# Loading the second image's last tile between the stores of the third output tile, in an attention and convolution kernel

**Profile.** The page is one execution under the profiler, slowest core; times in us unless marked ns, Lnnn a source line. Parts: engine busy times, 40 slices in busy tenths (PEclk is TensorE's granted clock), DMA queues, the critical chain, the costliest instruction groups (busy, mean ns, idle before and its releaser), DMA issues.

```text
span 638.9 us, 16773 instructions; the slowest of 8 cores (631.1 to 638.9 us)
## 1 busy us (share of the span) xinstructions
PE 576.4 (90%) x7291; PEld 326.8 (51%) x7291; DVE 435.0 (68%) x694; ACT 364.7 (57%) x521; POOL 174.5 (27%) x131
## 2 busy tenths in 40 slices
PE   0259899999999999999999899999899999999993
PEld 0258648485544445444457858484444445444441
DVE  3779756374599999786697955464499999531233
ACT  0498532122268887867869442223258887875553
POOL 1286123321025553300002023322025664400000
PEclk9999999999999999999999999999989999999997
DMA  8910010013655524434370600003645522030333
GB/s 235 326 41 3 2 68 5 0 24 117 192 154 134 152 65 136 173 132 145 120 264 2 195 6 4 1 17 118 186 119 155 164 61 62 1 114 19 132 133 131
DMA packets 28412, 65.59 MB, mean 103 GB/s; under 512 B 5898, under 2 KB 14130, under 8 KB 26930
## 3 DMA queue, kind: packets, MB, share of 16 engines
q1 hardware_dynamic: 27760, 64.35, 32.2%
q10 hardware_dynamic: 578, 0.15, 0.2%
HBM read 35.82 MB, written 17.83 MB: 84 GB/s over the span
## 4 chain that ended last, share of the span: by engine, by line
PE 53%; DVE 31%; issue 6%; ACT 5%; DMA 3%; POOL 1%; DVEq 0%; SPq 0%; ACTq 0%
PE banks L1530 21%; DVE banks L1073 12%; PE banks L1353 9%; PE banks L1388 6%; PE banks L1503 6%; DVE feat L1005 4%; PE banks L1395 3%; DVE bn_s L847 3%; DVE feat L1101 2%; DVE pad L1034 2%; DMA stage<-x 2%; PE banks L1371 2%; DMA att<-pad 1%; PE banks L1578 1%; ACT pix L709 1%
## 5 line engine op out<-in xcount | busy, mean ns | idle before, releaser
L1530 PE MATMUL banks<-pix,w 128*128 128x512 f16 x768 | 168.6, 379 | 1.6 <-ACT work L672 1.1
L1503 PE MATMUL banks<-pad,diag 64*64 64x512 f16 x648 | 148.7, 383 | 3.5 <-DMA att<-pad 2.7
L1505 PE MATMUL banks<-att,diag 64*64 64x512 f16 x648 | 148.8, 383 | 0.0
L1507 PE MATMUL banks<-att,diag 64*64 64x512 f16 x648 | 148.8, 383 | 0.0
L1509 PE MATMUL banks<-pad,diag 64*64 64x512 f16 x648 | 148.8, 383 | 0.0
L1530 PEld LDWEIGHTS banks<-pix,w 128*128 128x128 f16 x768 | 74.5, 98 | 90.9 <-ACT work L672 3.1
L1503 PEld LDWEIGHTS banks<-pad,diag 64*64 64x64 f16 x648 | 67.6, 108 | 65.0 <-issue 12.7
L568 POOL TENSOR_TENSOR pix<-work,pix 128x1024 f16<-128x1024 f32 x32 | 68.3, 2136 | 95.1 <-ACT pix L680 95.1
L1073 DVE SCALAR_TENSOR_TENSOR banks<-feat,small,banks 128x1024 f32<-128x1024 f32 (+1 forms) x72 | 91.3, 1270 | 1.5
L690 ACT ACTIVATE att<-banks,c,i 128x512 f32<-128x512 f32 x64 | 49.4, 776 | 49.2 <-PE banks L1530 39.2
L1509 PEld LDWEIGHTS banks<-pad,diag 64*64 64x64 f16 x648 | 67.6, 108 | 4.4
(11 more groups left out here) (219 smaller groups left out, 1028.1 us busy)
## 6 DMA issues: line engine op xcount, KB each, us to landing
stage<-x SPq DMA_DIRECT2D x32, 512.0 KB, 4.9
y<-feat SPq DMA_DIRECT2D x64, 256.0 KB, 2.5
att<-pad SPq DMA_DIRECT2D x128, 82.5 KB, 2.4
pad<-x SPq DMA_DIRECT2D x3, 2048.0 KB, 11.4
stage<-x SPq DMA_DIRECT2D x2, 2048.0 KB, 9.7
stage<-x SPq DMA_DIRECT2D x2, 1024.0 KB, 9.9
att<-x SPq DMA_DIRECT2D x1, 2048.0 KB, 20.2
feat<-x SPq DMA_DIRECT2D x1, 2048.0 KB, 26.9
```

The costliest lines, as they stand in the source:

```text
L1503: mm(out[1][0:H], diag[0:H, t % 2, ws, i, 0, :], img16[0:H, xs, r + HR:r + ROWS, dx:dx + WW], start=first, stop=end)
L1505: mm(out[1][H:P], diag[0:H, t % 2, ws, i, 1, :], swap[0:H, k_sw, xs, dy:dy + HR, dx:dx + WW], start=first, stop=end)
L1507: mm(out[0][0:H], diag[H:P, t % 2, ws, i, 1, :], swap[H:P, k_sw, xs, dy:dy + HR, dx:dx + WW], start=first, stop=end)
L1530: ins = mm(pw_ps[n], w16[:, t, ws, u * P:(u + 1) * P], hid[:, j, t, hs, :], start=(t == 0 and ws + hs == 0), stop=(t == T - 1 and ws == 1))
```

**Old kernel.**

- time, median of 3 runs: 639.33 us
- the profiled execution: its time: 640.75 us
- the profiled execution: span of the slowest core: 638.9 us
- spans of the 8 cores: 631.1 to 638.9 us
- TensorE matmul busy: 576.4 us (90%)
- VectorE busy: 435.0 us (68%)
- ScalarE busy: 364.7 us (57%)
- GpSimd busy: 174.5 us (27%)
- chain that ended last, by engine: TensorE 53%, VectorE 31%, issue 6%, ScalarE 5%, DMA 3%

**Reference program.**

```python
# x: (16, 512, 64, 64) float32
x = x + L0(_gn(x), bases)      # K = 64 bases, three rounds of attention
x = x + L1(_gn(x), ...)        # depthwise 3x3, prune, pointwise 512x512, prune

def L0(feats, bases):
    f = feats.reshape(B, C, H * W)
    b = _l2norm(bases, axis=1)
    for _ in range(3):
        attention = softmax(einsum('bcn,bck->bnk', f, b), axis=2)
        b = _l2norm(einsum('bcn,bnk->bck', f, _l1norm(attention, axis=1)), axis=1)
    return einsum('bck,bnk->bcn', b, attention)

def L1(x, ...):
    h = prune(relu(bn(depthwise3x3(x) + dw_b)), 4.0)     # a channel whose maximum is under the threshold becomes 0
    return prune(relu(bn(pointwise(h) + pw_b)), 0.001)

def _gn(v):                     # 32 groups of 16 channels, over all pixels
    return (g - mean(g)) / sqrt(var(g) + 1e-5)
```

**Modification.** SyncE issues the load of the second image's tile 3 between the fourth and the fifth store of output tile 2. Before, it issued it behind the eight stores of output tile 1 and ahead of the eight of output tile 2. The load of tile 2 stays where it was.

```diff
                 for u in range(T):
                     for h in range(PARTS):
                         px = slice(h * N // PARTS, (h + 1) * N // PARTS)
+                        if not last and u == 2 and h == PARTS // 2:
+                            load_x(b + 1, 3)
                         sp.wait_ge(y_ok, nth(y_ok, b, PARTS * u + h + 1))
                         sp.dma_start(ov[b, u, :, px], feat[:, u, px]).then_inc((y_top if h < PARTS // 2 else y_out)[u], 16)
-                    if not last and u < 2:
+                    if not last and u < 1:
                         load_x(b + 1, u + 2)
```

**Forecast.** The prediction took the end to be set by the chain through the second image's tile 3, with TensorE nearly always busy. 639.3 us plus 3.0 us of late statistics gave about 642.3 us, range 639.4 to 645.3.

**Effect.** New time over old: 1.0078, so slower.

The kernel got slower: 643.78 us (median of 6 runs, 641.67 to 645.81) against 639.4 us, a ratio of 1.0078 with a 95% interval of 1.0056 to 1.0101. By the medians that is 4.4 us, by the ratio 5.0 us. The profiled execution took 644.95 us; its slowest core, core 6, had a span of 643.2 us, and the eight spans went from 632.9 to 643.2 us.

The account below looks back on a forecast made before the run.

Parts of the forecast that it names:

- the chain and the step into it: Image hand-over: tile 3's load, VectorE's statistics, TensorE's averaging matmul; load issued 5.0 us later with 0.7 us to spare.
- the time to landing: Load of the second image's tile 3: 9.5 to 10.5 us from issue to landing instead of 11.0.
- the strongest way to the other side: Load lands in about 7 us, statistics slip under 0.5 us, VectorE regains 1.95 us: about 638.0 us; no chance given.
- the sum: Whole kernel: 639.3 us before plus 3.0 us of late statistics, about 642.3 us.
- What was to come back: Off the path: stores land sooner, GpSimd's low part of tile 2 and power suffer less, saving VectorE about 1 us.

**Why the prediction was right in direction and range, and too small in size.**

**The main cause.** The change issues the load of the second image's tile 3 4.9 us later (3.20 us after VectorE's start on output tile 2, instead of 1.71 us before it), and that load had only 1.3 us to spare on the mean of the cores. It also took 0.6 us longer to land. VectorE's statistics of tile 3 therefore started 4.15 us later (mean of 8 cores, 14.11 against 9.96 us after VectorE's start on output tile 2), and TensorE, which runs in a fixed order and is 90% busy, stood still for 4.56 us on the mean instead of 0.39 ahead of the small matmul that averages them. With the load waiting for the same part of the output tile but issued ahead of all stores, the statistics were still 3.0 us late and the kernel 0.62% slower. With a wait for the first part of the tile only, the statistics were 1.07 us late and the kernel 0.28% slower; with the load behind all eight stores they were 8.2 us late and it was 1.46% slower. The time goes up with the lateness of this load. Behind TensorE's wait comes a second cost: its clock fell to half, which made the second image's first large work another 1.9 us late on the mean.

**Right: the chain and the step into it.** The prediction said that the load had 0.7 us to spare on the profiled core, would be issued 5.0 us later, and that TensorE's wait for the statistics, 0.39 us before, would take up the rest. The issue moved by 4.91 us, VectorE's idle time ahead of the statistics was released by the load's landing, and TensorE's by the statistics.

**Wrong in size: the time to landing.** The prediction took 9.5 to 10.5 us instead of 11.0, on the argument that less competes with a load that starts later, and so had the statistics 2.8 to 3.8 us late. The load took 10.9 us on the mean, and 11.3 when the change was run again, against 10.3 before: 4.91 us of later issue and 0.58 of longer landing, less the 1.34 to spare, are the 4.15 us of the statistics. Stores issued ahead of a load lengthen it: none ahead and eight behind gave 10.1 to 10.3 us on the mean in three kernels, eight ahead gave 12.3. Four ahead gave 10.3 to 11.3 in the four executions that had them so, where the single cores go from 8.5 to 12.3 us; the share of these four is thus about half a microsecond and not sharply measured. Taking four of the stores from behind the load gained nothing that outweighed it, and the landing in about 7 us that the prediction named as the strongest way to the other side came on no core: the shortest with the change was 9.5 us. The Trainium skill, "DMA: Bandwidth & Descriptors", section "Two DMAs through the same engine are not ordered", says that within one queue of one DMA engine descriptors start in order but are pipelined. The traces agree: on the slowest core of the profile before, the load was issued 2.5 us ahead of the first store and landed 0.2 us behind it, at 329.1 against 328.9 us, while the seven later stores landed behind the load. With all eight issued ahead they landed in 2.4 to 6.6 us (the medians of the eight cores), and in 6.7 to 9.3 us behind the load. The core taken for the sum also had a slow load before, 11.0 us against 9.1 on the fastest core, and so a smaller reserve than the mean.

**Missed: TensorE's clock.** The prediction had TensorE late, but at the same pace behind its wait. On seven of eight cores the granted clock fell from 1.00 to 0.50 (2.4 to 1.2 GHz) in the wait, and on six of these seven the six pointwise matmuls behind it took 2.72 us instead of 1.46, on the seventh 1.87. From the averaging matmul to the first logits of the second image it was 14.43 us on the mean instead of 12.52: 1.9 us that the sum did not have. The 4.15 us of late statistics and these 1.9 us make the 6.1 us by which the first logits were late (33.96 against 27.89). With 20 matmuls put into the wait, whose results nothing uses, only the clock was mended: the statistics stayed 4.2 us late, the granted clock stayed at 1.00 on all cores, the first logits came 1.6 to 2.2 us earlier than with the change, and the ratio was 1.0055 instead of 1.0078 and 1.0072. The Trainium skill, "TensorE: Matmul & The Clock Gate", section "Wait — 56ns, not 53.3ns?", gives 426.7 ns from one 512-column matmul to the next on the cold array and 215.7 ns on the warm one. The trace agrees: in the chain that ended last on the slowest core, twelve of these matmuls took 2.59 us at the full clock (0.22 us each), and six took 2.58 us at half of it (0.43 us each):

```profile
339.16 2.58 PE banks L1532 x6
...
343.03 2.59 PE banks L1532 x12
```

**What was to come back: the number came, for another reason.** The prediction expected VectorE's wait for GpSimd's power to shrink from 1.95 us, as sooner stores would let GpSimd's low part of tile 2, which it does ahead of the power, begin sooner. The wait fell to 0.66 us, but the low part began later (17.8 us after VectorE's start on output tile 2 on the slowest core, 14.8 before), since the last four stores now stood behind a load that was itself issued 4.9 us later. The wait shrank because the power's own input, which comes from the late statistics, came later still: GpSimd, done with the low part, stood idle for 2.40 us until VectorE gave it.

```profile
342.30 0.55 POOL L518 TENSOR_TENSOR small<-small 128x1 f32<-128x1 f32 x1 [2.40 <-DVE small L867]
```

Only ScalarE's wait for the first four stores, 0.92 us before, went away as forecast. None of it moved the end, as the prediction said: VectorE's next work on tile 3 waited for ScalarE before (1.71 us) and after (2.40 us), and ScalarE for the last pointwise matmuls.

**How the number came into the range.** In part by luck. The landing and the clock were sized too small, by about 0.9 us (4.15 against the middle of 2.8 to 3.8) and by 1.9 us, and what did not reach the end of a core, about 0.9 us on the mean, went the other way.

**What stays open.** The first logits were 6.1 us late on the mean, the time only 4.4 to 5.0 us. In the profiled executions the mean span of the eight cores grew by 5.2 us (633.4 to 638.6): the 6.1 us, less 0.1 us by which VectorE was on output tile 2 sooner, less 0.7 us by which the stretch behind the first logits was shorter (288.3 against 289.0 us). Why that stretch was shorter was not followed to a cause. The share of the clock in the end time is about 1 us, with intervals that overlap. Whether the order of stores and load costs time at the end is open too: the kernel with none ahead and the change lie within each other's intervals, and only its time to landing differs.

**What to carry to other kernels.**

Before a load is moved, find in the profile when it lands and when it is first used, on every core: the difference is all that may be given away, and here it was 1.3 us on the mean against a delay of 4.9. If an engine in fixed order waits behind it, add to the delay what TensorE's clock costs after the wait, by rows of the same work at both levels. In the one queue seen here, what was issued ahead landed sooner: put ahead what somebody waits for.

**What the runs showed of the hardware that was not expected.**

- TensorE's clock fell after idle times of 2.07 and 2.17 us on two cores of the kernel whose load waits for one part, and after 1.79 us on a core of the kernel with 14 filling matmuls. It did not fall after 3.18 us on a core of the change. Where the idle time was 3.25 us or more, it fell on every core of every kernel. So the length of this idle time alone did not decide it here.
- Once fallen, it stayed at 0.50 while TensorE was already busy: on core 6 with the change the windows show 0.50 up to 342 us, more than 3 us after the averaging matmul at 338.58.
- A 2 MB load took longer to land with 2 MB of stores issued ahead of it (12.3 us on the mean, 10.6 to 13.2) than with the same stores issued behind it (10.1 us, 9.0 to 10.7).
